# The last layer's sixteen groups placed in the loop's last four bodies

## The edit

The separate function of the last layer goes. Its work is placed in bodies 14 to 17: each group has a place number (nine places to a body); its statistics come three places ahead of its neighbour sum, its normalised rows two ahead, its product, addition and store two behind. Every engine does a place's work at a fixed point of the body. The subtraction that forms the low half of the rows moves from VectorE to GpSimd. The buffers and PSUM banks are ones that the attention and the first layer have left.

```diff
--- before.py
+++ after.py
+LAST_BODY = GROUPS - 2
+LAST_PLACES = [2, 4, 6, 8, 10, 12, 14, 16, 18, 19, 20, 21, 22, 23, 25, 31]
...
+class Last:
+
+    def __init__(self, body, place):
+        def at(p):
+            return [At(0, c) for c in range(GROUPS) if LAST_PLACES[c] == p]
+        p = (body - LAST_BODY) * 9 + place
+        self.stats, self.rows, self.sums, self.out = at(p + 3), at(p + 2), at(p), at(p - 2)
+
...
+        conv_full = y
+        conv_rows = [att_rows[:].rearrange("p a c b f -> p a (c b f)").rearrange("p a (b f) -> p a b f", b=GROUP), wh]
+        conv_aT = [att_hT, kT[0]]
+        sum_ps = side_ps[:, 2:4, :]
+        last_ps = side_ps[:, 0:2, :].rearrange("p c t -> p (c t)").rearrange("p (b f) -> p b f", b=GROUP)
...
+                tail = isinstance(g.index, int) and g.index >= LAST_BODY
+                self.last = [Last(g.index, place) if tail else None for place in range(8)]
+                self.last += [Last(g.index - 1, 8) if tail else None]
+                self.ending = Last(g.index, 8) if tail else None
...
+            def last(now, place):
+                if not now.last[place]:
+                    return
+                for at in now.last[place].stats:
+                    dve.wait_ge(x_done, (at.index + 1) * CHUNKS)
+                    if at.index > 0:
+                        dve.wait_ge(conv.moments_ready, at.index * GROUP)
+                    for b in range(GROUP):
+                        stats(conv, at, b)
+                    moments(conv, at)
+                for at in now.last[place].out:
+                    dve.wait_ge(conv_biased, at.index + 1)
+                    for i in range(2):
+                        dve.wait_ge(conv_y_ready, at.index * 2 + i + 1)
+                        xh = k.x[:, bass.ds(at.index * GROUP + 2 * i, 2), :]
+                        dve.tensor_tensor(xh, xh, last_ps[:, 2 * i:2 * i + 2, :], ALU.add).then_inc(conv_x_ready, 1)
+                for at in now.last[place].sums:
+                    for c in range(CHUNKS):
+                        dve.wait_ge(conv_a_hi, at.index * CHUNKS + c + 1)
+                        dve.tensor_tensor(conv_aT[at.parity][:, LO, c, :], sum_ps[:, c, :], conv_aT[at.parity][:, HI, c, :],
+                                          ALU.subtract).then_inc(conv_a_lo, 1)
...
+            def last(now, place):
+                if not now.last[place]:
+                    return
+                for at in now.last[place].rows:
+                    pool.wait_ge(conv.rows_hi, at.index + 1)
+                    pool.tensor_tensor(conv_rows[at.parity][:, LO], conv_full[:], conv_rows[at.parity][:, HI],
+                                       ALU.subtract).then_inc(conv.rows_lo, 1)
+                    xg = k.x[:, group(at.index), :]
+                    pool.tensor_tensor(xg, xg, k.conv_bias[:].broadcast_to([P, GROUP, FEATURES]), ALU.add).then_inc(conv_biased, 1)
+                for at in now.last[place].stats:
+                    rstd(conv, at)
...
+            def last(now, place):
+                if not now.last[place]:
+                    return
+                for at in now.last[place].sums:
+                    if at.index == 0:
+                        act.wait_ge(v_ready, GROUPS * 2)
+                        act.wait_ge(scores_ready, GRAPHS)
+                    if at.index > 1:
+                        act.wait_ge(conv_y_ready, (at.index - 1) * 2)
+                    for c in range(CHUNKS):
+                        act.wait_ge(conv_a_ready, at.index * CHUNKS + c + 1)
+                        act.copy(conv_aT[at.parity][:, HI, c, :], sum_ps[:, c, :]).then_inc(conv_a_hi, 1)
+                for at in now.last[place].rows:
+                    act.wait_ge(conv.rstd_step, (at.index + 1) * 4)
+                    if at.index == 0:
+                        act.wait_ge(gat_done, GROUPS)
+                        act.wait_ge(mixed_in, GROUPS * 2)
+                        act.wait_ge(att_hT_in, GROUPS * HT_DMAS)
+                    act.wait_ge(conv.rows_lo, at.index)
+                    for b in range(GROUP):
+                        act.activation(conv_full[:, b, :], k.x[:, at.index * GROUP + b, :], ACT.Relu,
+                                       scale=conv.rstd[:, b:b + 1], bias=conv.neg_mean[:, b:b + 1]).then_inc(conv.full_ready, 1)
+                    act.wait_ge(conv.full_ready, (at.index + 1) * GROUP)
+                    if at.index > 1:
+                        act.wait_ge(conv_a_ready, (at.index - 1) * CHUNKS)
+                    act.copy(conv_rows[at.parity][:, HI], conv_full[:]).then_inc(conv.rows_hi, 1)
...
+                if now.late and 0 < i < 4 and now.last[0]:
+                    pe.wait_ge(conv_x_ready, 2 * sum(len(now.last[p].out) for p in range(2 * i + 1)))
...
+            def last(now, work, place):
+                for at in work.out:
+                    pe.wait_ge(conv_a_lo, (at.index + 1) * CHUNKS)
+                    pe.wait_ge(conv_x_ready, at.index * 2)
+                    if now.late:
+                        i = (place - 1) // 2
+                        pe.wait_ge(mixed_ready, now.mixing(min(i, 1)).n + 1)
+                        pe.wait_ge(x_ready, now.closing(i).n + 1)
+                    for b in range(GROUP):
+                        last = product(pe, last_ps[:, b, :], lambda a, c: conv_aT[at.parity][:, a, c, nodes(b)],
+                                       lambda m, c: k.w[:, m, SPLIT["conv"] + c, :])
+                        if b % 2:
+                            last.then_inc(conv_y_ready, 1)
+                for at in work.sums:
+                    pe.wait_ge(conv.rows_lo, at.index + 1)
+                    pe.wait_ge(conv_a_lo, at.index * CHUNKS)
+                    pe.wait_ge(masked, GRAPHS * 2)
+                    for c in range(CHUNKS):
+                        for b in range(GROUP):
+                            last = product(pe, sum_ps[:, c, nodes(b)], lambda a, i: conv_rows[at.parity][:, a, b, half(c)],
+                                           lambda m, i: k.adjT[:, m, :], chunks=1)
+                        last.then_inc(conv_a_ready, 1)
+
...
+                        work = now.last[p] if p < 8 else now.ending
+                        if work:
+                            last(now, work, p)
...
-def conv_layer(nc, sem, dram, k):
...
-        for layer in (graph_layers, conv_layer):
-            layer(nc, sem, dram, k)
+        graph_layers(nc, sem, dram, k)
```

More of the change, by code:

```diff
@@ L316, in graph_layers @@
             settled = sem("mid_settled")
-        gat, att, gru = Norm("gat"), Norm("att"), Norm("gru")
+        gat, att, gru, conv = Norm("gat"), Norm("att"), Norm("gru"), Norm("conv")
         streams = [Stream(j) for j in range(2)]
@@ L386, in graph_layers @@
         x_done = sem("gru_x_done")
+        conv_full = y
[3 more added lines that the diff above has]
+        last_ps = side_ps[:, 0:2, :].rearrange("p c t -> p (c t)").rearrange("p (b f) -> p b f", b=GROUP)
+        conv_biased = sem("conv_biased")
+        conv_a_ready = sem("conv_a_ready")
+        conv_a_hi = sem("conv_a_hi")
+        conv_a_lo = sem("conv_a_lo")
+        conv_y_ready = sem("conv_y_ready")
+        conv_x_ready = sem("conv_x_ready")
+        stored = sem("conv_stored")
         gat_hT_in = sem("gat_hT_in")
@@ L580, in turn_mixed @@
                                        mixed_split[j][:].rearrange("p a f -> p (a f)")).then_inc(mixedT_in[j], 16)
+            def last(now, place):
+                if now.last[place]:
+                    for at in now.last[place].out:
+                        sp.wait_ge(conv_x_ready, (at.index + 1) * 2)
+                        sp.dma_start(dram["out"].rearrange("b n d -> n b d")[:, group(at.index), :],
+                                     k.x[:, group(at.index), :]).then_inc(stored, 16)
             def body(now):
@@ L608, in body @@
                     turn_state(now.before[1])
+                for place in range(-1, 3):
+                    last(now, place)
                 if now.load:
@@ L625, in body @@
                     turn_prob(now.scored(2))
+                for place in range(3, 8):
+                    last(now, place)
             pipeline(sp, body)
+            sp.wait_ge(stored, GROUPS * 16)
         @block.vector
@@ L857, in body @@
                     renew(before)
+                last(now, -1)
                 if now.scored(0):
@@ L864, in body @@
                     finish(now.ended)
+                last(now, 0)
                 others(now, 0)
+                last(now, 1)
                 if now.start:
@@ L884, in body @@
                     renew(before)
+                last(now, 2)
                 others(now, 1)
@@ L889, in body @@
                     reset(step)
+                last(now, 3)
+                last(now, 4)
                 renorm(now, 1)
@@ L904, in body @@
                     renew(before)
+                last(now, 5)
                 renorm(now, 2)
@@ L912, in body @@
                     reset(step)
```

(51 more changed lines are left out.)

## What the kernel has to compute

```python
h = jnp.maximum(_layernorm(x, axis=-1), 0.0)
x = x + gat(h, adj, W, a, beta)          # layer 0
h = jnp.maximum(_layernorm(x, axis=-1), 0.0)
x = x + attention(h, adj, ...)           # layer 1
h = jnp.maximum(_layernorm(x, axis=-1), 0.0)
x = x + gated(h, adj, adj, ...)          # layer 2: three recurrent steps
h = jnp.maximum(_layernorm(x, axis=-1), 0.0)
y = jnp.einsum('nm,bmd->bnd', adj, h)    # layer 3
x = x + jnp.einsum('bnd,do->bno', y, weight) + bias
```

## Where the time went without the edit

| | us |
|---|---|
| device time, median of 3 (lowest, highest) | 1389.52 (1388.35, 1391.27) |
| profiled execution, its own time | 1389.01 |
| its span | 1387.2 |
| TensorE busy in the span | 1165.3 |
| VectorE, ScalarE, GpSimd busy | 934.6, 936.6, 874.6 |
| start of the last layer's first instruction | 1278.40 |

### Its profile

One profiled execution on the slowest core, in us unless ns is written; L12 is line 12 of the kernel. 1 busy time (PEld: TensorE's weight loads), 2 busy tenths in 40 slices (PEclk: granted clock), 3 DMA queues, 4 the chain that ended last, 5 costly groups with the idle time before them and its releaser, 6 DMA issues. The chain is left out here.

```text
span 1387.2 us, 29776 instructions
## 1 busy us (share of the span) xinstructions
PE 1165.3 (84%) x10214; PEld 687.3 (50%) x10214; DVE 934.6 (67%) x2743; ACT 936.6 (68%) x1931; POOL 874.6 (63%) x843
## 2 busy tenths in 40 slices
PE   0346678699999999989999999998999999985676
PEld 0233444455555555555555555555555555442565
DVE  6356765668686768677777686868576665442897
ACT  1356777686868686868786868686777774542664
POOL 3233554677676767776868676767576675432685
PEclk9977779899999999999999999999999999997799
DMA  4223455444445545454545564443343252100123
GB/s 142 57 65 77 101 97 104 88 92 85 92 85 93 85 83 92 86 78 84 96 83 97 83 99 80 86 82 66 73 85 70 54 104 53 32 16 16 46 91 106
DMA packets 372609, 111.14 MB, mean 80 GB/s; under 512 B 352112, under 2 KB 372336, under 8 KB 372464
## 3 DMA queue, kind: packets, MB, share of 16 engines
q1 hardware_dynamic: 372464, 109.29, 41.2%
HBM read 12.79 MB, written 8.39 MB: 15 GB/s over the span
## 5 line engine op out<-in xcount | busy, mean ns | idle before, releaser
L61 PE MATMUL mid_gate_ps<-mid_aT,w_split 128*128 128x512 f16 x1152 | 259.4, 379 | 6.7 <-ACT mid_r L1157 6.7
L61 PEld LDWEIGHTS mid_gate_ps<-mid_aT,w_split 128*128 128x128 f16 x1152 | 109.2, 98 | 142.9 <-ACT mid_r L1157 14.8
L980 POOL TENSOR_TENSOR mid_prob<-mid_score,mid_prob 128x512 f16<-128x512 f32 x128 | 167.5, 1328 | 12.2 <-ACT mid_prob L1197 12.2
L941 POOL TENSOR_TENSOR mid_rh<-mid_r,mid_rh 128x512 f16<-128x512 f32 x96 | 109.6, 1162 | 97.6 <-ACT mid_rh L1163 97.6
L1188 ACT ACTIVATE mid_score<-mid_score,mid_row_min 128x128 f32<-128x128 f32 x512 | 160.4, 392 | 7.5 <-DVE mid_row_min L756 7.5
L930 POOL TENSOR_TENSOR mid_new<-mid_new,mid_h 128x512 f32<-128x512 f32 x96 | 121.3, 1281 | 68.7 <-ACT mid_new L1142 68.5
L756 DVE CUSTOM_DVE_ANT_0 mid_score<-mid_side_ps,mask_bias 128x128 f32<-128x128 f32 x512 | 113.8, 284 | 34.8 <-issue 17.9
L61 PE MATMUL mid_a_ps<-mid_aT,w_split 128*128 128x512 f16 x576 | 132.4, 379 | 3.8 <-DVE x_res L745 3.8
L61 PE MATMUL mid_a_ps<-mid_rh,w_split 128*128 128x512 f16 x576 | 132.3, 379 | 1.0 <-POOL mid_rh L941 0.8
L61 PE MATMUL mid_gate_ps<-mid_hT,w_split 128*128 128x512 f16 x576 | 132.9, 380 | 0.1
L935 POOL TENSOR_TENSOR mid_hT<-mid_h,mid_hT 128x512 f16<-128x512 f32 x64 | 72.7, 1157 | 88.3 <-ACT mid_hT L1152 88.3
(11 more groups left out here) (163 smaller groups left out, 2657.5 us busy)
## 6 DMA issues: line engine op xcount, KB each, us to landing
x_res<-in_x SPq DMA_DIRECT2D x16, 512.0 KB, 4.7
out<-x_res SPq DMA_DIRECT2D x16, 512.0 KB, 2.9
raw_weights<-in_weights SPq DMA_DIRECT2D x1, 3328.0 KB, 16.5
mid_probT<-mid_prob SPq DMA_TRANSPOSE x64, 4.5
mid_mixedT<-mid_mixed_split SPq DMA_TRANSPOSE x64, 2.8
rows<-in_rows SPq DMA_DIRECT2D x1, 512.0 KB, 4.1
mid_rows<-mid_hT SPq DMA_TRANSPOSE x32, 4.7
raw_weights<-in_weights SPq DMA_DIRECT2D x1, 256.0 KB, 2.8
```

The costliest lines, as they stand in the source:

```text
L61: last = pe.matmul(out, stationary(a, c), moving(b, c), start=start and c == 0 and n == 0, stop=stop and c == chunks - 1 and n == len(PART ...
L941: pool.tensor_tensor(rh[:, LO, c, :], r[:, c, :], rh[:, HI, c, :], ALU.subtract).then_inc(rh_lo, 1)
L980: pool.tensor_tensor(prob[x.parity][:, LO, heads(h), :], score[x.parity][:, heads(h), :], prob[x.parity][:, HI, heads(h), :], ALU.subtract ...
```

## Measured

Change in run time: +1.7%.

The changed kernel took 1413.08 us (median of 4, 1412.66 to 1413.63) against 1390.05 us before in the same comparison: ratio 1.0167, 95% interval 1.0149 to 1.0184. It is 23 us slower, where 32 us faster was forecast.

The account below looks back on a forecast made before the run. It took TensorE to bound the last bodies: 63 us of matmuls less 17 us of gaps put the last transposes 46 us later, plus 7 us of stalls, then a 25 us chain: 1357 us, between 1342 and 1376.

Parts of the forecast that it names:

- TensorE bounds the last bodies, the other engines the separate stage: Before the change: TensorE busy 62.67 of 65 us in the last bodies; VectorE 75.52 of 87.20 us in the separate stage.
- The fifteen groups' matmuls add 63 us: In the last bodies, fifteen groups of 48 matmuls, 4.2 us each, run ahead of the last transposes and add 63 us.
- They fill 17 us of gaps: TensorE's gaps before the last transposes, 11.34 us, 4 us and some 2 us, take in 17 us of the added matmuls.
- 7 us of new stalls: GpSimd's low half of the rows and bias addition, about 7 us a group, add 7 us of stalls in the bodies.
- One group's chain of about 25 us behind the last transposes: After the last transposes, group 15 needs the finished state; its chain from statistics to store takes about 25 us.
- The way to a slower kernel: In-order lists: a late neighbour sum blocks a recurrence link; eight or so steps lose 8 us each, 1400 us; chance 0.04.

## Looking back

### Why the prediction was wrong

The forecast was 1357 us, and the kernel took 1413 us, 23 us more than before. **The main cause of the slowdown is the order of GpSimd's list.** In four steps of the recurrence GpSimd was to form the low half of a last-layer group's rows, and to add the bias, ahead of the low half of the reset state. Its input for those rows came from ScalarE, which made it only behind the update gate of the same step. TensorE waited 31.3 us in all for the reset state, 28.7 us of it in these four. With those calls moved behind it, and nothing else changed, the wait was 0.5 us and the kernel took 1391.1 us, ratio to before 0.9997 (0.9983 to 1.0010): 22 of the 23 us.

Point by point, for the stretch of the last four bodies (from body 14's first matmul to the last transposes of the gated layer):

- *TensorE bounds the last bodies, the other engines the separate stage.* Right for the kernel before, but it did not carry over. In the changed bodies TensorE was busy 197.5 of 252.6 us, as a share less than before (124.5 of 143.6).
- *The fifteen groups' matmuls add 63 us.* Nearly right: they were busy 68.2 us (23.5 and 21.0 in the products, 12.0 and 11.7 in the neighbour sums).
- *They fill 17 us of gaps.* Nearly right: the 11.3 us wait for the transposed state is gone, and 3.3 us of two smaller ones, 14.6 us together.
- *7 us of new stalls.* **This is the step that failed.** The new waits were 50.9 us: 31.3 for the reset state, 8.3 for the last layer's own addition to x, 7.9 for which the profile shows no releaser, and 3.4 for the reset gate. The 7 us were taken from the amount of GpSimd's work. That amount was about right (its busy time grew by 91.9 us, 6.1 us a group, where 7 were counted), while most of the cost lay in where that work stood in the list relative to ScalarE's. With the 14.6 us that closed, and 0.3 us of shorter gaps, TensorE's idle time grew by 36.0 us where the forecast had it fall by 10 (7 less 17), and its busy time by 73.0 us where 63 were counted. Part of that, 8.4 us, is the matmuls on the reset states, many of which came late (22.4 to 30.8 us): the twelve behind the first stall took 4.31 us at a granted clock of 0.63, and twelve with no such stall ahead of them 2.76 us at 1.00. The two differences, 46 and 10 us, make up the miss of 56 us.
- *One group's chain of about 25 us behind the last transposes.* Right: 25.4 us.
- *The way to a slower kernel: a late neighbour sum blocks a link of the recurrence, in some eight steps, 8 us each, 1400 us.* It named the right kind of mechanism, a late piece ahead of a link in an in-order list, and gave it 4%. The piece was another (the rows and not the neighbour sum), and four steps were struck, 7.2 us each on average. Its 1400 us do not follow from its terms either: 64 us in place of the 7 make 1414 us. That either figure lies near the measured 1413 is luck, since the steps that were struck lost 29 us and not 64. The order of the calls in the code was enough to see the fault: GpSimd's place 0 ahead of the reset state, ScalarE's place 0 behind the update gate.

The order explains the loss against before, not the whole miss of 56 us. With the order right the kernel was still 34 us above the forecast. About half of that is what GpSimd's work costs by its amount. With the order right and the bias added to only 32 of the 256 features (the rest of the output lacks it) the kernel took 1374.6 us, ratio 0.9901 (0.9879 to 0.9923), 16.5 us less. In the changed kernel's order the same cut of the bias addition gave 1397.8 us, 15.3 us less and still slower than before (ratio 1.0049, 1.0031 to 1.0067). What is left is about 18 us. In the kernel with the right order and the short addition, TensorE was idle 23.7 us in these bodies, where the forecast's sum leaves 9 (19.1 - 17 + 7), and its busy time had grown by 65.6 us where 63 were counted. These are again mostly new waits: 7.2 us for the reset gate, 6.5 for the addition to x, 5.2 with no releaser shown. What each of them is worth was not tried.

Forming the low half of the rows on VectorE instead, as before the change, did not help: 1415.0 us in the changed kernel's order, and 1399.7 us with the order right, 8.5 us more than with it on GpSimd. Moving one group's neighbour sum a place later, on top of the right order, removed a 5.3 us wait for the reset gate but brought one of 6.3 us ahead of the candidate, and the waits with no releaser ahead of neighbour sums grew from 7.9 to 13.0 us; the kernel took 1397.2 us. How few stalls a better list of places could reach was not tried.

### What to carry to other kernels

When a task is spread over engines that each run their list in order, compare the lists link by link. A task's part on one engine may stand ahead of a critical link only if its inputs are made ahead of that link on every other engine. Here TensorE was 96% busy in part of the bodies before (62.7 of 65 us), and work that other engines must feed closed 14.6 us of its waits and opened 50.9; price new stalls only once the feeding chain at that very place has been followed. Work that is moved in also delays what runs beside it, so the duration of the neighbours is a term of the sum.

### What the runs showed of the hardware

VectorE's operations on two SBUF inputs grow longer beside GpSimd. In the changed kernel the update of the state (mid_h, 0.68 us each by the median of 96) took up to 2.83 us, two of them 5.37 us together, while GpSimd ran a subtraction and a bias addition (timelines of VectorE and GpSimd, kernel after):

```profile
1308.16 5.37 DVE L778 SCALAR_TENSOR_TENSOR mid_h<-mid_new,mid_h 128x512 f32<-128x512 f32 x2
```
```profile
1307.90 2.33 POOL L1073 TENSOR_TENSOR mid_gat_wh<-mid_gat_y,mid_gat_wh 128x1024 f16<-128x1024 f32 x1 [0.81 <-ACT mid_gat_wh L1336]
1310.19 2.79 POOL L1076 TENSOR_TENSOR x_res<-x_res,conv_bias 128x1024 f32<-128x1024 f32 x1
```

The three such lines of the recurrence were busy 42.5 us in the bodies before the change, 57.3 us after it, and 62.4 us with GpSimd's rows moved behind the reset state, for the same 52 instructions. Those that read PSUM did not grow: the split of the gated layer's neighbour sums (mid_aT) took 0.69 us at most in all its 96 executions in the changed kernel, two of them 1.36 us together from 1165.20 us on, while GpSimd worked from 1164.56 to 1166.83 us. The Trainium skill, SBUF — State Buffer, section "Who interferes with whom", states that a VectorE instruction with two SBUF inputs contends with a GpSimd instruction that reads SBUF, and that one with at most one SBUF input, outside VectorE's two-port modes, does not. The trace agrees on both: up to 2.83 us in place of 0.68 for mid_h, which has two SBUF inputs, and never over 0.69 us for mid_aT, which has one. The same section calls the port pair that the two engines share an exclusive lock. The rows above are in line with that: the two mid_h instructions ended at 1313.5 us, 0.55 us after GpSimd's second one.
